# Local attention: query norms kept in PSUM for the bias, the fourth key norm behind the values, reciprocals ahead of the rotation

**Profiler page.** The page is one execution under the profiler, slowest core; times in us unless marked ns, Lnnn a source line. Parts: engine busy times, 40 slices in busy tenths (PEclk is TensorE's granted clock), DMA queues, the critical chain, the costliest instruction groups (busy, mean ns, idle before and its releaser), DMA issues. The chain is left out here.

```text
span 2186.4 us, 41611 instructions
## 1 busy us (share of the span) xinstructions
PE 1907.6 (87%) x13692; PEld 1175.0 (54%) x13692; DVE 1735.1 (79%) x4333; ACT 1291.2 (59%) x2668; POOL 950.5 (43%) x875
## 2 busy tenths in 40 slices
PE   6968988976999999777999996899997978899986
PEld 3313333325777777445777772455554645555544
DVE  3649999965888888566888875799986969898866
ACT  4964444443666666513454453687876747877765
POOL 0359999933000000163444451455553435455435
PEclk9979999996999999986999998999999989999999
DMA  1022323212111120164022002443331023333300
GB/s 68 3 82 107 124 87 143 79 78 80 39 40 40 40 78 1 74 177 147 23 59 59 28 12 73 98 95 73 92 80 44 1 71 88 79 90 72 72 6 34
DMA packets 69108, 149.23 MB, mean 68 GB/s; under 512 B 13608, under 2 KB 22592, under 8 KB 66688
## 3 DMA queue, kind: packets, MB, share of 16 engines
q1 hardware_dynamic: 68896, 146.60, 23.1%
HBM read 81.66 MB, written 16.12 MB: 45 GB/s over the span
## 5 line engine op out<-in xcount | busy, mean ns | idle before, releaser
L552 DVE TENSOR_TENSOR_SCAN ms_st<-ms_ring,ms_inp 128x1024 f32<-128x1024 f32 x128 | 286.1, 2278 | 3.3 <-ACT ms_ring L508 1.1
L593 PE MATMUL ms_p_y<-ms_st,k_consts 128*128 128x512 f32 x512 | 251.2, 614 | 33.1 <-DVE ms_st L552 32.6
L1933 POOL TENSOR_TENSOR at_pr<-at_pr,at_rs 128x256 f32<-128x256 f32 x256 | 159.8, 644 | 259.5 <-DVE at_rs L1867 259.2
L1754 ACT ACTIVATE at_pr<-at_ms,at_nb,at_rnq 128x128 f32<-128x128 f32 x512 | 246.1, 484 | 37.4 <-DVE at_nb L1859 37.2
L830 ACT ACTIVATE mo_hid<-mo_p_up,b_gw 128x512 f32<-128x512 f32 x256 | 169.6, 692 | 131.2 <-PE mo_p_up L94 130.5
L508 ACT ACTIVATE ms_ring<-a_delta 128x1024 f32<-128x1024 f32 x128 | 131.5, 1028 | 170.0 <-DVE ms_st L552 170.0
L1311 ACT ACTIVATE ba_pT<-ba_p_t 128x512 f32<-128x512 f32 x240 | 133.1, 596 | 162.5 <-PE ba_p_t L1195 160.6
L1162 POOL TENSOR_SCALAR_AFFINE_SELECT ba_pT<-ba_pT 128x512 f32<-128x512 f32 x224 | 138.9, 637 | 169.0 <-ACT ba_pT L1311 167.8
L593 PEld LDWEIGHTS ms_p_y<-ms_st,k_consts 128*128 128x128 f32 x512 | 88.3, 189 | 194.0 <-DVE ms_st L552 124.0
L87 DVE TENSOR_TENSOR mo_hid_lo<-mo_hid,mo_hid_hi 128x512 fp32r<-128x512 f32 x256 | 173.5, 691 | 15.0 <-ACT mo_hid_hi L834 9.6
L1329 DVE CUSTOM_DVE_ANT_0 ba_dump<-ba_p_s,c_cm,ba_gmin 128x256 f32<-128x256 f32 x384 | 162.5, 479 | 22.3 <-PE ba_p_s L1177 21.1
(11 more groups left out here) (263 smaller groups left out, 5135.0 us busy)
## 6 DMA issues: line engine op xcount, KB each, us to landing
at_partner<-at_sent SPq DMA_DIRECT2D x512, 64.0 KB, 2.0
a_h<-B_scratch SPq DMA_DIRECT2D x32, 512.0 KB
ms_B_rest<-B_scratch SPq DMA_DIRECT2D x32, 512.0 KB, 4.0
mo_wb<-w_scratch SPq DMA_DIRECT2D x8, 2048.0 KB
at_v_mid<-at_v SPq DMA_DIRECT2D x24, 512.0 KB, 5.0
qk_scratch<-c_hi SPq DMA_DIRECT2D x32, 256.0 KB, 4.6
c_kst<-qk_scratch SPq DMA_DIRECT2D x16, 416.0 KB
c_qx<-qk_scratch SPq DMA_DIRECT2D x64, 104.0 KB
```

The source lines that it names most:

```text
L552: nc.vector.tensor_tensor_scan(st[:, at % NT, :], ring[at % ND][:, :], inp[:, at % NI, :], 0.0, ALU.mult, ALU.add).then_inc(st_done, 1)
L593: last = nc.tensor.matmul(p_y[:, c, a, :], ident, st[:, at % NT, a * TILE:(a + 1) * TILE], start=False, stop=n == NS - 1)
L1754: nc.scalar.activation(pr[:, H % RP, c, :], ms[:, H % 2, c, :], ACT.Exp, bias=nb[:, H % 2, c:c + 1], scale=rnq[:, i, 4 * hf + c:4 * hf + c ...
L1933: nc.gpsimd.tensor_tensor(part, part, rs[:, H % 2, 2 * p:2 * p + 2].unsqueeze(2).to_broadcast([P, 2, QT]), ALU.mult).then_inc(pn_done, 1)
```

**Timings so far.**

| what | value |
|---|---|
| median of the runs | 2189.86 us |
| the profiled execution: time / span | 2188.09 us / 2186.4 us |
| mean granted TensorE clock | 0.949 |
| busy over the span: PE, DVE, ACT, POOL | 87%, 79%, 59%, 43% |
| bias instructions (L1859), whole program | 128, one a slot |
| bias instructions in the stretch 1460 to 1660 us | 45 |

**Computes.**

```python
q = l2norm(q) * qs;  k = l2norm(k) * ksc          # 8 heads of 64 channels
q, k = rotary_xpos(q, k)                          # x * cos * scale + rotate_half(x) * sin * scale
bk, bv = look_around(bk), look_around(bv)         # windows of 64: the own one and the one before
sim = einsum('bhwid,bhwjd->bhwij', bq * 8, bk)    # 64 queries x 128 keys
sim = where(mask, -max, sim)
attn = softmax(sim)
x = x + (attn @ bv) @ wo
```

**Patch.** Three things. The capped inverse query norms, until now written to `rnq` in SBUF alone, are also written to unused columns of the second score bank in PSUM (`p_norms`), by one more small VectorE instruction for each half sequence, and the bias reads them there; because the bias reads the bank of the scores, TensorE's next scores wait for the bias in place of the maxima, and ScalarE's first exponential of a half sequence waits for `rnq` itself. The sums of squares of the fourth key unit are issued behind the value product of slot 4 in place of ahead of the projection, and their inverse norm moves from slot 4 to slot 5 on ScalarE. On VectorE the two reciprocals of a slot come ahead of the rotation.

```diff
+        p_norms = p_score[1][:, 2 * KW:2 * KW + NI * HF].rearrange("q (i h) -> q i h", h=HF)
...
 # TensorE, scores(H)
                     if H >= 1:
-                        pe.wait_ge(max_done, 4 * H)
+                        pe.wait_ge(bias_done, H)
...
 # TensorE, the list of a slot
-                    if h == 4 and is_half(s + 1):
-                        squares_k(s + 1, 3)
                     if h == 3 and is_half(s + 1):
                         squares_q(s + 1)
                     if is_unit(g + LEAD):
...
                     if h in (0, 4) and is_half(s + 1):
                         value_product(s + 1, 2 + h // 4)
+                    if h == 4 and is_half(s + 1):
+                        squares_k(s + 1, 3)
...
 # ScalarE, exponential(H, c)
                     act.wait_ge(bias_done, H + 1)
+                    if H % NH2 == 0 and c == 0:
+                        act.wait_ge(rnq_done, H // NH2 + 1)
...
 # ScalarE, the list of a slot
                         inverse_norm(s + 1, 2)
+                    if h == 5 and is_half(s + 1):
+                        inverse_norm(s + 1, 3)
                     for c in (2, 3):
                         if is_score(g + 1):
                             exponential(g + 1, c)
...
-                    if h == 4 and is_half(s + 1):
-                        inverse_norm(s + 1, 3)
...
 # VectorE, leave_norms(s)
+                    at = 2 * KW + j * NT * HF
+                    nc.vector.tensor_scalar(p_score[1][:, at:at + NT * HF], p_v[:, 0:NT * HF], NORM_CAP, None, ALU.min
+                                            ).then_inc(pnorm_done, 1)
...
 # VectorE, bias(H)
-                        dve.wait_ge(rnq_done, H // NH2 + 1)
+                        dve.wait_ge(pnorm_done, H // NH2 + 1)
                     dve.wait_ge(max_done, 4 * H + 4)
                     nc.vector.scalar_tensor_tensor(out=nb[:, H % 2, :], in0=mx[:, H % 2, :], scalar=-1.0,
-                                                   in1=rnq[:, i, 4 * hf:4 * hf + 4], op0=ALU.mult, op1=ALU.mult
+                                                   in1=p_norms[:, i, 4 * hf:4 * hf + 4], op0=ALU.mult, op1=ALU.mult
                                                    ).then_inc(bias_done, 1)
...
 # VectorE, the list of a slot
-                    if is_unit(g + LEAD):
-                        rotate(g + LEAD)
                     if is_score(g + 1):
                         inverse_sum(g + 1, 0)
                         inverse_sum(g + 1, 1)
+                    if is_unit(g + LEAD):
+                        rotate(g + LEAD)
                     if is_score(g):
                         evacuate(g)
```

More of the change, by code:

```diff
@@ L1502, in local_attention @@
         rnq_done = m.sem("rnq_done")
+        pnorm_done = m.sem("pnorm_done")
         v_mm = m.sem("v_mm")
```

**Outcome.** The kernel now needs 1.3% less time.

The kernel takes 2161.09 us, the median of 4 runs (2156.89 to 2161.37); before, on the same chip, 2188.95 us. The ratio is 0.9866, 95% interval 0.985 to 0.9883: faster by 1.3%, 27.9 us between the medians. The profiled execution took 2161.37 us with a span of 2159.3 us, against a span of 2186.4 us; the granted TensorE clock is 0.951 against 0.949.

The account below looks back on a forecast made before the run. VectorE was to fall from 4.0 to about 3.5 us a slot, leaving TensorE (4.08 busy of 4.44) as the bound. Taking 0.37 us off each of 128 slots, 47 us, gave 2143 us, between 2112 and 2170.

Parts of the forecast that it names:

- the bias's time was a hold: VectorE's bias, 0.16 us when GpSimd is idle, takes 0.98 us because it is held until GpSimd's addition ends.
- the PSUM copy would bring the gain: Bias reading a PSUM input avoids the hold, freeing about 0.51 us a slot, 65 us of VectorE over 128 slots.
- The guard: Early reciprocals start GpSimd's division and addition some 1.4 us earlier, ending before the next bias, so key scaling isn't held.
- the fourth norm's move takes away TensorE's wait for the logarithm: Moving the fourth key norm removes TensorE's wait, 33.1 us in all, which delays the projection, the square and the rotation.
- VectorE pays nothing for the early reciprocals: Reciprocals ahead of the rotation cost VectorE nothing, as the rotation waits for ScalarE's square after the same exponentials.
- The sum: In the attention, 0.37 us a slot saved over 128 slots, 47 us in all, giving 2143 us.
- the next bound: TensorE, 4.08 us busy of 4.44 a slot, becomes the bound; at 4.08, 128 slots save 46 us at most.
- The rival, slower through scores that wait for the bias with the hold passed on: Scores waiting for the bias, and the hold passed to key scaling, lengthen each slot 0.1 us: 2203 us; chance of slower 0.03.

**Why the direction was right and the size was too large.**

**The main cause.** The kernel became 27.9 us faster (ratio 0.9866) because its program order changed: with reciprocals first and the fourth norm later, GpSimd's addition mostly ends before VectorE's bias (20 of 128 biases start beside an addition, before 87), and TensorE doesn't stop for the logarithm. These two orders alone, with the bias still read from SBUF, gave 2158.99 us, ratio 0.986, the whole gain. Alone, the reciprocals gave 0.9933 and the fourth norm 0.9948.

**That the bias's time was a hold: right.** The prediction read a bias of 0.98 us that ended with GpSimd's addition as a wait for that addition, and 0.16 us as the work. In the kernel before, 88 of 128 biases were over 0.2 us, the longest 1.23 us, and each of the 88 ended within 30 ns of the end of a GpSimd operation. With norms in PSUM all take 157 to 160 ns, even where the addition runs. The Trainium skill, in "SBUF — State Buffer", section "Who interferes with whom", has this as a rule: a VectorE instruction with two SBUF inputs contends with a GpSimd instruction that reads SBUF, and one with at most one SBUF input, outside the two-port modes, doesn't. The traces agree, 0.16 against up to 1.23 us.

**That the PSUM copy would bring the gain: wrong, the order did.** The prediction gave the 65 us of freed VectorE time to the PSUM input and thought of the early reciprocals mainly as a guard that keeps the key scaling from being held in the bias's place. Alone, the PSUM input gave 0.9956, since 44 of 64 key scalings, which also read SBUF twice, were then held in the bias's place (median 1268 ns, 693 in the whole change). Without it the other two parts gave everything (0.986), with only 22 biases still held. That the early reciprocals act through the hold was tested: with the division still early but the addition put back beside the bias 98 biases were held and the ratio was 0.9945, close to the 0.9948 of the norm's move alone; up to 7.5 us of that loss can be TensorE's waits for the late additions. The guard was the mechanism.

**That the fourth norm's move takes away TensorE's wait for the logarithm: right.** 33.1 us of wait fell to nothing, and the slot in which it stood shrank from 6.45 to 5.13 us. With this move alone it shrank to 5.35 us.

**That VectorE pays nothing for the early reciprocals: half right.** The reason given was that the rotation waits for a square that ScalarE does after the same exponentials, so that the wait is only met one instruction earlier. With this order changed alone, the idle time ahead of the reciprocals rose from 5.5 to 34.2 us, and that ahead of the rotation fell from 64.5 to 56.0 us only: its wait for the query squares fell from 43.4 to 27.9 us, but other waits grew. The two together idle 20 us more. VectorE could afford it, since its bias fell from 85.9 to 27.2 us, and the kernel became 0.7% faster.

**The sum: 47 us forecast, 27.9 measured; this is the step that failed.** It took 0.37 us off each of 128 slots, which is all of the idle time that TensorE had in the stretch it read. Two terms were mis-sized.
- The slots. The addition runs only while units are still rotated. In the last 9 slots of a call only the first bias was held before, and they took 27.7 us before and over 28 us after; 25 of the 27.1 us of span came from the first 48 slots of a call, 96 in all. The mean of 4.44 us a slot that the sum rested on had mixed these, at 4.74, with short ones from the end of the call.
- The gain of a slot. In those 96 slots it was 0.26 us. TensorE, which the prediction rightly named as the next bound, had 42 us of idle time there and kept 25, and its busy time fell by 8 us (17 + 8 = 25). Of the 25 us that stayed some 21 are waits for VectorE's copy of the turned probabilities, so the time that VectorE gave up did not all reach TensorE.

**Where the rest went.** VectorE's busy time fell by 46.5 us where its bias fell by 65.7: the early reciprocals take 5.2 us more, and the cast and the subtraction that split the block's input take 7.0 us more, because GpSimd's work, which moved, now holds them. Of the eight slots of a half sequence six became shorter, by 3.39 us together, and two longer. With H as the number of a slot in its call, the slot after the bias with H%8=2 grew from 4.65 to 5.72 us, 1.07 us, 13 us over the 12 such slots. There the rotation now waits 1.2 us, 1.0 of it because the partner transfers of two units earlier stand on the sync queue behind the shifted value copies: over the whole trace its waits for those transfers rose from 6.7 to 16.4 us. In a kernel that leaves out three quarters of these copies from the second sequence on, the 8 slots that this reaches fell from 5.45 to 4.57 us, and the other 4 stayed at 6.3; the span fell by 5.8 us in one execution, a difference that the medians do not settle. In the kernel before these slots waited 0.1 us for transfers: the delay was hidden behind VectorE's other work. The slot after H%8=7 grew by 0.25 us.

**The rival, slower through scores that wait for the bias with the hold passed on.** The second half of it happened when the PSUM part stood alone, and even so the kernel was faster (2178.9 us against 2189.48). The first half is small: TensorE's weight loads for the scores idled 13.9 us for the bias in the whole change, where they had idled 10.6 us for the maxima.

**What to carry to other kernels.**

A tiny instruction with a long and uneven time may be waiting: look for the other engine's instruction that ends with it. When it is a hold between two engines, moving the other engine's work out of the way can be worth more than giving one instruction another source, since the hold passes to the next instruction of the same kind. Count only the slots that have the hold, and before giving a freed time to the sum, ask in each slot of the period which transfer or engine comes next.

**What the runs showed of the hardware that was not expected.**

In these traces a VectorE instruction with both inputs in SBUF that starts beside GpSimd's addition waits until the addition ends, and its profile row shows the wait as busy time: four elements a partition ended with the addition, and with the PSUM part alone a key scaling of 512 elements, started 0.56 us into an addition of 1.28 us, ended 0.55 us after it (1517.75 + 1.27 against 1517.19 + 1.28), with 0.68 us as its time when free. The lines of the kernel after at 1513.5 us, VectorE and GpSimd, show the other order:

```profile
1513.56 0.68 DVE L87 TENSOR_TENSOR at_sh_lo<-d_y,at_sh_hi 128x512 fp32r<-128x512 f32 x1
...
1513.69 1.68 POOL L1935 TENSOR_TENSOR at_q<-at_own,at_partner 128x512 f32<-128x512 f32 x1
```

Here VectorE's subtraction, both inputs in SBUF, started first and kept its 0.68 us, and the addition behind it took 1.68 us in place of 1.28. In these examples the one that starts first is not delayed, and the order of the work decides which that is.

Two SBUF inputs are not the only case. The cast that splits the block's input reads one SBUF operand; in 12 of its 16 instances it now starts 0.1 us into a GpSimd division and takes 0.77 to 0.79 us, where the same 12 started 0.5 us into one before and took 0.41 to 0.42 us. Its row before, then after:

```profile
L82 DVE CAST at_sh_hi<-d_y 128x512 fp32r<-128x512 f32 x16 | 6.9, 432 | 1.6 <-PEq L51 1.6
...
L82 DVE CAST at_sh_hi<-d_y 128x512 fp32r<-128x512 f32 x16 | 11.3, 706 | 1.7 <-PEq L51 1.7
```
